# Run and bucket tables of a graph kernel: marks and prefix sums on TensorE for 23 comparisons on VectorE

**Trace summary.** One profiled execution on the slowest core, in us unless ns is written; L12 is line 12 of the kernel. 1 busy time (PEld: TensorE's weight loads), 2 busy tenths in 40 slices (PEclk: granted clock), 3 DMA queues, 4 the chain that ended last, 5 costly groups with the idle time before them and its releaser, 6 DMA issues. The chain is left out here.

```text
span 4455.3 us, 64529 instructions
## 1 busy us (share of the span) xinstructions
PE 3421.9 (77%) x14936; PEld 2553.9 (57%) x14938; DVE 2472.1 (55%) x6037; ACT 1073.4 (24%) x2364; POOL 396.3 (9%) x380
## 2 busy tenths in 40 slices
PE   1879327777666699999899999999999520999910
PEld 0555214444333488888788888788888420666600
DVE  7987889999987677777611111311111451444466
ACT  0421003479999300000000000000000100222222
POOL 1530010000000000000000000000000025000077
PEclk6987559999999799999999999999999655999955
DMA  2001014245556577767577677677777432222222
GB/s 87 1 1 43 15 50 177 115 193 240 245 245 249 197 242 243 244 235 245 212 245 249 242 248 244 236 243 242 248 243 242 160 130 85 63 64 64 64 92 90
DMA packets 197068, 754.25 MB, mean 169 GB/s; under 512 B 22742, under 2 KB 105969, under 8 KB 123123
## 3 DMA queue, kind: packets, MB, share of 16 engines
q1 hardware_dynamic: 163764, 568.99, 37.3%
q10 hardware_dynamic: 22464, 157.36, 8.5%
q0 software_dynamic: 10752, 26.81, 1.8%
HBM read 539.62 MB, written 213.45 MB: 169 GB/s over the span
## 5 line engine op out<-in xcount | busy, mean ns | idle before, releaser
L1081 PE MATMUL psum<-counts_slot,h_hi 128*128 128x512 f32 x3528 | 1111.8, 396 | 31.5 <-DMA counts_slot<-counts 31.5
L1081 PE MATMUL psum<-counts_slot,h_lo 128*128 128x512 f32 x3528 | 1091.6, 391 | 0.0
L932 PE MATMUL psum<-hot_col,hot_lane 128*128 128x512 bf16 x2208 | 579.2, 401 | 250.9 <-DVE hot_col L907 172.9
L1081 PEld LDWEIGHTS psum<-counts_slot,h_hi 128*128 128x128 f32 x3528 | 655.5, 189 | 161.8 <-issue 33.1
L1081 PEld LDWEIGHTS psum<-counts_slot,h_lo 128*128 128x128 f32 x3528 | 665.2, 189 | 141.7
L932 PEld LDWEIGHTS psum<-hot_col,hot_lane 128*128 128x128 bf16 x2208 | 309.0, 145 | 521.4 <-issue 445.0
L907 DVE TENSOR_SCALAR hot_col<-iota_h,step_cols 128x512 bf16<-128x512 f16 x2208 | 607.8, 363 | 0.0
L1250 DVE TENSOR_TENSOR z<-psum,bn_rows 128x256 f32<-128x256 f32 x147 | 62.5, 425 | 778.5 <-PE psum L1108 777.3
L1235 DVE TENSOR_TENSOR bn_rows<-bn_rows,counts_slot 128x512 f32<-128x512 f32 (+1 forms) x624 | 412.5, 661 | 39.5 <-DVE bn_rows L1235 23.1
L957 ACT COPY bucket_tiles<-psum 128x512 f32<-128x512 f32 (+1 forms) x637 | 362.0, 568 | 194.3 <-POOLq L943 177.3
L960 ACT COPY psum<-zeros 128x512 f32<-128x512 f32 x636 | 384.4, 604 | 0.0
(11 more groups left out here) (286 smaller groups left out, 3720.6 us busy)
## 6 DMA issues: line engine op xcount, KB each, us to landing
counts_slot<-counts SPq DMA_DIRECT2D x396, 1024.0 KB, 4.8
counts<-bucket_tiles ACTq DMA_DIRECT2D x132, 1024.0 KB, 3.9
counts_slot<-counts SPq DMA_DIRECT2D x36, 1280.0 KB, 5.4
w<-in_L_ffn_w SPq DMA_DIRECT2D x32, 512.0 KB, 10.2
counts<-bucket_tiles ACTq DMA_DIRECT2D x12, 1280.0 KB, 4.5
slot_rows<-zeros SPq DMA_DIRECT2D x1, 14464.0 KB
slot_x<-slot_rows SPq DMA_DIRECT2D x113, 128.0 KB, 2.0
slot_out<-slot_y SPq DMA_DIRECT2D x113, 128.0 KB, 1.7
```

The source lines that it names most:

```text
L932: nc.tensor.matmul(mem.psum[:, bass.ds(bank, CHUNK)], hot_lane[:, j, :, i], hot_col[:, j, i, :], start=False, stop=False, skip_group_check ...
L1081: last = nc.tensor.matmul(sums_of[parity(n)][a][:, :], form(rows[:, s, a * P:(a + 1) * P]), form(mem.slot[b % SLOTS][:, i * CHUNK:(i + 1) ...
```

**Old kernel.**

| what | value |
| --- | --- |
| time, median of 3 runs (lowest to highest) | 4459.38 us (4457.94 to 4460.94) |
| profiled execution: its time; span of its trace | 4457.04 us; 4455.3 us |
| busy in the span: TensorE, VectorE, ScalarE, GpSimd | 77%, 55%, 24%, 9% |
| mean granted TensorE clock | 0.892 of full speed |
| 585 to 625 us: busy VectorE, TensorE, GpSimd; granted clock | 32.57 us, 7.28 us, 0; 0.59 |
| 730 to 1390 us (building the counts): busy VectorE, TensorE; granted clock | 625.15 us, 468.55 us; 0.98 |
| aggregation matmuls (two groups of 3,528) | 1111.8 us and 1091.6 us |

**Task.**

```python
xn = layernorm(x)                                    # x: (6250, 256) f32
h = xn.at[0].set(mask_embed)
deg = maximum(segment_sum(ones(200000), dst, 6250), 1)[:, None]
for i in range(3):
    agg = segment_sum(h[src], dst, 6250) / deg       # as matrix products with a table of edge counts
    z = agg @ Wl[i] + b[i] + h @ Wr[i]
    z = (z - rmean[i]) * rsqrt(rvar[i] + 1e-5) * gamma[i] + beta[i]
    h = (relu(z) if i != 2 else z) + h
x = x + h + linear_attention(xn)
x = x + moe(layernorm(x))                            # 16 experts, 2 of them per node
```

**Patch.** The table of the runs' end steps is no longer copied to all lanes. Each end step is split into its lane (low 7 bits) and its tile (the bits above), and both are written as one-hot masks. Thirteen small matmuls, one per sort block, add their products in PSUM: a matrix of marks with a count at each step (v = 0) or bucket (v = 1) where runs end. A matmul with a triangular matrix sums the marks along the lanes, one with ones gives the total of each column, and VectorE adds the running sum of the totals. The turning back of the sorted keys on TensorE no longer waits for the comparisons.

```diff
+        lane_hot, tile_hot = sb("run_lane_hot", [P, 2, BLOCKS, P], BF16), sb("run_tile_hot", [P, 2, BLOCKS, STEP_TILES], BF16)
...
+        marks, totals, carry = (sb(n, [P, 2, STEP_TILES], F32) for n in ("run_marks", "run_totals", "run_carry"))
...
 
                 lagged(turn, attention)
                 pe.wait_ge(moved, 2)
-                pe.wait_ge(spread_ready, 1)
-                wide = [d.bitcast(F32) for d in (s_sb[:], d_sb[:])]
-                for v in range(2):
-                    for c in range(0, KEY_COLS, CHUNK):
-                        w = min(CHUNK, KEY_COLS - c)
-                        last = nc.tensor.matmul(mem.psum[:, 2048 * v + c:2048 * v + c + w], ones[:], wide[v][:, c:c + w], start=True, stop=True)
-                last.then_inc(spread_ps, 1)
-
-                pe.wait_ge(counted, 1)
+                for v, n in enumerate((STEP_TILES, BUCKET_TILES)):
+                    pe.wait_ge(spread_ready, v + 1)
+                    for c in range(BLOCKS):
+                        last = nc.tensor.matmul(bank[4 + v][:, 0:n], lane_hot[:, v, c, :], tile_hot[:, v, c, 0:n], start=(c == 0), stop=(c == BLOCKS - 1))
+                    last.then_inc(marks_ps, 1)
+                for v, n in enumerate((STEP_TILES, BUCKET_TILES)):
+                    pe.wait_ge(marks_ready, v + 1)
+                    nc.tensor.matmul(bank[6 + v][:, 0:n], mem.tri, marks[:, v, 0:n], start=True, stop=True)
+                    nc.tensor.matmul(bank[6 + v][:, n:2 * n], ones[:], marks[:, v, 0:n], start=True, stop=True).then_inc(prefix_ps, 1)
+
                 first = 0
                 for g in range(2):
                     for i in range(SORT_BLOCKS[g]):
...
                 step1(nc.vector.scalar_tensor_tensor(out=last_f[:, 0, :], in0=last_f[:, 0, :], scalar=float(TILES), in1=last_f[:, 1, :], op0=ALU.mult, op1=ALU.add))
                 step1(nc.vector.scalar_tensor_tensor(out=spread[:, 1, :], in0=last_f[:, 0, :], scalar=float(BUCKETS - 1), in1=mem.far, op0=ALU.min, op1=ALU.add))
                 step1(nc.vector.tensor_tensor(spread[:, 0, :], spread[:, 1, :], mem.run_no, ALU.add))
-                for v, to in enumerate((s_sb, d_sb)):
-                    last = nc.vector.tensor_tensor(to[:].bitcast(F32).rearrange("p (c e) -> p c e", e=P), mem.ident.rearrange("p (o e) -> p o e", o=1).to_broadcast([P, BLOCKS, P]),
-                                                   spread[:, v, :].rearrange("p (c o) -> p c o", o=1).to_broadcast([P, BLOCKS, P]), ALU.mult)
-                last.then_inc(spread_ready, 1)
+                step1(nc.vector.tensor_copy(spread_i[:], spread[:]))
+                nc.vector.tensor_scalar(digits_i[:, 0], spread_i[:], P - 1, None, ALU.bitwise_and)
+                step1(nc.vector.tensor_scalar(digits_i[:, 1], spread_i[:], 7, None, ALU.logical_shift_right))
+                step1(nc.vector.tensor_copy(digits[:], digits_i[:]))
+                for v, n in enumerate((STEP_TILES, BUCKET_TILES)):
+                    each = lambda k, w: digits[:, k, v, :].rearrange("p (c o) -> p c o", o=1).to_broadcast([P, BLOCKS, w])
+                    count = lambda w: mem.iota[:, 0:w].rearrange("p (o e) -> p o e", o=1).to_broadcast([P, BLOCKS, w])
+                    nc.vector.tensor_tensor(tile_hot[:, v, :, 0:n], count(n), each(1, n), ALU.is_equal)
+                    nc.vector.tensor_tensor(lane_hot[:, v], count(P), each(0, P), ALU.is_equal).then_inc(spread_ready, 1)
+
+                def before(v, n, to):
+
+                    dve.wait_ge(prefix_ps, v + 1)
+                    step1(nc.vector.tensor_copy(totals[:, v, 0:n], bank[6 + v][:, n:2 * n]))
+                    step1(nc.vector.tensor_tensor_scan(carry[:, v, 0:n], ones[:, 0:n], totals[:, v, 0:n], 0.0, ALU.mult, ALU.add))
+                    step1(nc.vector.tensor_tensor(carry[:, v, 0:n], carry[:, v, 0:n], totals[:, v, 0:n], ALU.subtract))
+                    step1(nc.vector.tensor_tensor(to, bank[6 + v][:, 0:n], carry[:, v, 0:n], ALU.add))
 
                 dve.wait_ge(moved, 2)
-                dve.wait_ge(spread_ps, 1)
-                def tally(k, inp, m, op, to, first=0):
-
-                    if k >= 2:
-                        dve.wait_ge(tallied, k - 1)
-                    nc.vector.scalar_tensor_tensor(out=junk[k % 2][:], in0=inp, scalar=mem.step_no[:, m:m + 1], in1=ones_bf[:],
-                                                   op0=op, op1=ALU.mult, accum_out=to[:, first + m:first + m + 1]).then_inc(tallied, 1)
-
-                for m in range(STEP_TILES):
-                    tally(m, mem.psum[:, 0:RUNS], m, ALU.is_lt, run_of)
-                dve.wait_ge(tallied, STEP_TILES)
+                for v, n in enumerate((STEP_TILES, BUCKET_TILES)):
+                    dve.wait_ge(marks_ps, v + 1)
+                    nc.vector.tensor_copy(marks[:, v, 0:n], bank[4 + v][:, 0:n]).then_inc(marks_ready, 1)
+                before(0, STEP_TILES, run_of[:])
                 nc.vector.tensor_copy(run_i[:], run_of[:]).then_inc(runs_ready, 1)
-                for m in range(BUCKET_TILES):
-                    tally(STEP_TILES + m, mem.psum[:, 2048:2048 + RUNS], m, ALU.is_le, table, 2 * STEP_TILES)
-                dve.wait_ge(tallied, STEP_TILES + BUCKET_TILES)
-                dve.sem_inc(counted, 1)
+                before(1, BUCKET_TILES, ends)
+                dve.wait_ge(marks_ready, 2)
+                step1(nc.vector.tensor_tensor(ends, ends, marks[:, 1, 0:BUCKET_TILES], ALU.add))
...
```

More of the change, by code:

```diff
@@ L223, in sort_stage @@
         turned = [mem.psum[:, 1024 * g:1024 * g + widths[g]] for g in range(2)]
-        junk, ones_bf = [sb(f"junk{k}", [P, RUNS], BF16) for k in range(2)], sb("run_ones", [P, RUNS], BF16)
+        lane_hot, tile_hot = sb("run_lane_hot", [P, 2, BLOCKS, P], BF16), sb("run_tile_hot", [P, 2, BLOCKS, STEP_TILES], BF16)
+        same = lane_hot[:].rearrange("p v c e -> p (v c e)")[:, 0:RUNS - EXACT // P]
+        digits_i, digits = sb("spread_digits_i", [P, 2, 2, BLOCKS], I32), sb("spread_digits", [P, 2, 2, BLOCKS], F32)
+        marks, totals, carry = (sb(n, [P, 2, STEP_TILES], F32) for n in ("run_marks", "run_totals", "run_carry"))
         ones = sb("ones_f", [P, P], F32)
         last_i, last_f = sb("last_i", [P, 2, BLOCKS], I32), sb("last_f", [P, 2, BLOCKS], F32)
-        spread = sb("spread", [P, 2, BLOCKS], F32)
+        spread, spread_i = sb("spread", [P, 2, BLOCKS], F32), sb("spread_i", [P, 2, BLOCKS], I32)
         run_of, run_i = sb("run_of", [P, STEP_TILES], F32), sb("run_i", [P, STEP_TILES], I32)
@@ L239, in sort_stage @@
         evicted = [sem(f"evicted_{n}") for n in "ab"]
-        keys_out, spread_ready, spread_ps, runs_ready, table_ready, table_ps, words_ready, words_out = (
-            sem(n) for n in ("keys_out", "spread_ready", "spread_ps", "runs_ready", "table_ready", "table_ps", "words_ready", "words_out"))
+        marks_ps, marks_ready, prefix_ps = sem("marks_ps"), sem("marks_ready"), sem("prefix_ps")
+        keys_out, spread_ready, runs_ready, table_ready, table_ps, words_ready, words_out = (
+            sem(n) for n in ("keys_out", "spread_ready", "runs_ready", "table_ready", "table_ps", "words_ready", "words_out"))
         gathered = [sem(f"gathered_{k}") for k in range(5)]
-        tallied, counted, again_ps, again_out, parts_ready, parts_ps, lanes_out, cols_out = (
-            sem(n) for n in ("runs_tallied", "runs_counted", "sorted_ps", "sorted_out", "parts_ready", "parts_ps", "lanes_out", "cols_out"))
+        counted, again_ps, again_out, parts_ready, parts_ps, lanes_out, cols_out = (
+            sem(n) for n in ("runs_counted", "sorted_ps", "sorted_out", "parts_ready", "parts_ps", "lanes_out", "cols_out"))
         var_in, var_ready, bn_rstd, early_out = sem("bn_var_in"), sem("bn_var_ready"), sem("bn_rstd_ready"), sem("bn_rstd_out")
@@ L342, in _ @@
                 nc.gpsimd.memset(mem.xk[:, FULL, :], 0.0).then_inc(moved, 1)
-                nc.gpsimd.memset(ones_bf[:], 1.0)
                 nc.gpsimd.memset(ones[:], 1.0).then_inc(moved, 1)
@@ L491, in _ @@
                 nc.tensor.transpose(mem.psum[0:2 * STEP_TILES + BUCKET_TILES, 2048 + KEY_COLS:2048 + KEY_COLS + P], table[:], mem.ident).then_inc(table_ps, 1)
-                pe.wait_ge(counted, 2)
+                pe.wait_ge(counted, 1)
                 for i, (m0, n) in enumerate(parts):
@@ L822, in _ @@
                 dve.wait_ge(again_out, 1)
-                step1(nc.vector.tensor_tensor(junk[0][:, 0:RUNS - EXACT // P], mem.psum[:, 0:RUNS - EXACT // P], s_sb[:, 0:RUNS - EXACT // P].bitcast(F32), ALU.is_equal))
-                step1(nc.vector.reduce_max(mem.top[:, 0:1], junk[0][:, 0:RUNS - EXACT // P], X_AXIS))
+                step1(nc.vector.tensor_tensor(same, mem.psum[:, 0:RUNS - EXACT // P], s_sb[:, 0:RUNS - EXACT // P].bitcast(F32), ALU.is_equal))
+                step1(nc.vector.reduce_max(mem.top[:, 0:1], same, X_AXIS))
                 step1(nc.vector.tensor_scalar(mem.top[:, 0:1], mem.top[:, 0:1], float(EXACT), None, ALU.mult))
```

**Outcome.** New time over old: 0.9919, so faster.

The changed kernel took 4424.37 us (median of four runs, 4419.81 to 4429.82) against 4460.16 us (4457.94 to 4465.16) of the kernel before on the same chip: a ratio of 0.9919, 95% interval 0.9902 to 0.9936, so 35.8 us less. The profiled execution has a span of 4423.1 us, 32.2 us less than the 4455.3 us of before.

A forecast was written before the change was run, and what follows sets the result against it. The run table was taken to set the gathers' start, and the last gather the stage's end. Replacing 44.48 us by 9.8 gains 34.7, less 0.7 for overlap: 4459.4 - 34 = 4425.4 us, between 4419 and 4433.

The forecast's parts named there:

- The main cause: Between sort and count tiles: the run table starts the gathers, the last gather ends the stage; 44.48 us becomes 9.8.
- thirteen small matmuls at 2.5 us: On the way to the cast: matmuls for the second mask, 0.19 us each like a weight load; the first thirteen hide.
- Small conversions: In the new way to the cast: four conversions at about 0.2 us each, 0.8 us.
- The four masks: In the new way to the cast: two pairs of one-hot masks, 4.3 us together.
- The two prefix matmuls with the handing over: In the new way to the cast: two prefix matmuls, handing over included, 1.0 us.
- Short VectorE steps and the cast: End of the new way: four short VectorE steps and the cast of the run numbers, 1.2 us.
- Gathers slowed by other work of VectorE: Gather stage: VectorE's mask work now overlaps all gathers, whose latest ones took longer; 0.7 us taken off the gain.
- The rest only shifts: Rest of the kernel: it should only move ahead, giving 4459.4 - 34 = 4425.4 us.
- The feared lower clock in the aggregation: Aggregation matmuls, busy 2,203 us: earlier start leaves TensorE slower, 2% more is 44 us, about 4469 us; chance of slower 0.02.

**Why the prediction was right, and which term of it was off.**

The forecast was 4425.4 us; the kernel took 4424.37 us in place of 4460.16, and 4425.9 us when run again. The mechanism was the one forecast. One term of its sum was mis-sized, so that the gain was forecast about 2 us too low.

**The main cause, as forecast.** The gathers of the edge runs can start only when the run numbers are cast, and the last gathered part sets the end of the stage. The change cut the way from the sorted keys to that cast from 44.48 us to 7.44 us (43.33 to 7.43 in a second pair of traces), and everything behind it moved ahead by as much, but for at most 0.9 us. The old way was 3.7 us for two products of VectorE that lay the table out, 8.6 us in which it waited for TensorE to copy the table to all lanes, and 32.1 us for 18 comparisons and the cast. That the place counts, and not the work taken off VectorE, was shown by putting five comparisons of the old kind back, with results that nothing uses: ahead of the cast the kernel took 4434.45 us, and behind it, beside the gathers, 4424.58 us. So the five comparisons for the bucket ends, which the old kernel did beside the gathers, gave nothing when they went. The gathers also wait for the store of the sorted keys, but that landed 2.5 us after its issue at 582.65 us (first trace of the changed kernel), some 6 us ahead of the end of the cast, so it doesn't set their start in the changed kernel either.

**The step that failed: thirteen small matmuls at 2.5 us.** The second set of thirteen matmuls, that for the bucket ends, lies on the way to the cast (the first runs beside VectorE's masks), and the forecast priced each at 0.19 us, the duration of a weight load of f32 values in the kernel before. From the end of the second lane mask to the end of the second thirteen matmuls it was 0.56 us. The group of the changed kernel (ns: shortest, median, longest; first and last start in us):

```profile
L480 PEld LDWEIGHTS psum<-run_tile_hot,run_lane_hot x26: 104/104/116, 587.0 to 589.2; 128*128 128x128 bf16 x26
L480 PE MATMUL psum<-run_tile_hot,run_lane_hot x26: 167/175/188, 587.1 to 589.3; 128*128 128x18 bf16 x13, 128*128 128x5 bf16 x13
```

One load of these bf16 weights lasts 104 ns, so one after the other they would take 1.4 us and not 2.5; one matmul lasts 175 ns. Yet thirteen of each are done in 0.50 us: (0.50 - 0.175) / 12 is 27 ns from one start to the next. They overlap, and a duration of one is no price of one in a row. This was at a granted clock of 0.50, the 1.2 GHz level, which TensorE had held from 500 us on, with 11.2 us of work in the 86 us up to these matmuls. The Trainium skill ("TensorE: Matmul & The Clock Gate", "Wait — 56ns, not 53.3ns?") states that starts of matmuls never come closer than about 25 ns however few columns they have; the trace agrees, with 27 ns.

**The other terms held.** Small conversions: 0.8 us forecast, 0.77 measured. The four masks: 4.3 and 4.15. The two prefix matmuls with the handing over: 1.0 and 0.92. Short VectorE steps and the cast: 1.2 and 1.04. Together 9.8 us were forecast and 7.44 measured; the gain of the stretch was 37.0 us in place of 34.7. Of the 7.44 us, the second pair of masks (2.03 us) and the second thirteen matmuls (0.56) serve only the bucket ends, which the cast doesn't need; the order of the program puts them ahead of it. What it would give to move them behind the cast was not run.

**Gathers slowed by other work of VectorE: half right.** The forecast took 0.7 us off, as VectorE would now split the gathered keys into lanes and columns beside all of the gathers. It did so beside seven of the 18, and idled between. In the first trace of the changed kernel 0.90 us were lost: the row of gathers took 24.1 us in place of 23.5, and the last part waited 0.3 us longer for its data. In its second trace nothing was lost: the row took 23.5 us, and the last part came 26.71 us after the cast, against 26.72 before.

**The rest only shifts: held.** From the last gathered part to the end it is 3804.1 us in the first traces of both kernels, and between 3801.6 and 3807.5 in the four others. The feared lower clock in the aggregation did not come: its two groups of matmuls are busy 1110.8 and 1090.4 us, 2.2 us less than before.

**Why the time hides the error.** The forecast gain was 34 us. The times give 35.8 us, and 36.1 us in a second set of runs (4461.97 against 4425.9 us); the way to the cast and the gathers together give 36.1 and 36.0 us in the two pairs of traces. The forecast time is only 1.0 us from the measured one because the kernel before, too, took 0.8 us more than the 4459.38 us that the forecast started from, and that is luck. A miss of 2 us is hard to see in any case: the sort ends at another moment in each execution, as the next section but one shows, and single runs of the same kernel lie up to 11 us apart (4456.7 to 4467.9 us for the kernel before). The first profiled pair, with 32.2 us between the spans, would alone have looked like a gain that fell short.

**What to carry to other kernels.**

Look for the value that starts a queue of transfers, and cut the way to it; work beside the transfers is free as long as VectorE idles between their landings: here five comparisons, 9.4 us in all, fitted into 11.3 us of idle time. Counting by comparing every item with every position can be turned into one-hot marks, accumulated by small matmuls, and a prefix sum by a triangular matmul: each item then needs 128 comparisons for its lane and 18 for its tile in place of one with each of the 18 x 128 positions, which is 1,898 elements a lane on VectorE here (the first two masks) in place of 18 x 1,563. Small matmuls in a row are priced by the distance of their starts, not by the duration of one.

**What the runs showed of the hardware that was not expected.**

**The end of the sort moves with TensorE's granted clock.** The code up to there computes the same in all six traces (the changed kernel leaves out one GpSimd memset at its start), and still the last value of the spread came between 580.02 and 588.47 us. The stretch 300 to 480 us (length, busy us of TensorE, weight loads, VectorE, ScalarE and GpSimd, each with its count; then the granted clock, DMA share, GB/s), of the kernel before, the changed one, and the one with five comparisons ahead of the cast:

```profile
300.00:480.00 180.00, 153.29 (x508) 99.24 (x508) 137.82 (x298) 28.52 (x76) 0.00 (x0) 0.71 0.10 36
```

```profile
300.00:480.00 180.00, 158.12 (x500) 101.74 (x501) 136.17 (x294) 28.02 (x75) 0.00 (x0) 0.68 0.09 30
```

```profile
300.00:480.00 180.00, 158.99 (x491) 102.36 (x490) 132.51 (x286) 27.96 (x75) 0.00 (x0) 0.66 0.08 27
```

With a mean of 0.71 between the two levels the spread ended at 580.0 us, with 0.68 at 584.0, with 0.66 at 588.5. The other three traces fall in line: 0.71 and 580.1, 0.69 with 582.6 and 583.4. At a lower clock fewer matmuls (508, 500, 491) and fewer instructions of VectorE (298, 294, 286), the steps of the sort among them, are done by 480 us, though TensorE shows more busy time. VectorE also works on the attention there and waits for its matmuls: 26.6 us in the two traces at 0.71, 29.6 to 30.3 us in the three at 0.68 and 0.69, 32.6 us in the one at 0.66. This is read from six traces; no run set the clock, and none shows why it differs. So a difference of a few us between two single traces is read stage by stage, and not from the spans.

**Gathers are slowed by some work of VectorE and not by other work.** With five comparisons of the old kind put behind the cast of the run numbers, the gathers that ran wholly beside them took 0.94 to 0.96 us, the first one aside (1.17 us, as in every trace); each comparison reads PSUM, one tensor in SBUF and one column of scalars there. Of the gathers that ran beside the splitting of the keys, which reads SBUF alone, most took 1.04 us or more, the slowest here 1.57 (in ns: shortest, median, longest):

```profile
L364 POOL DMA_INDIRECT mix_weights_then_runs<-sorted_keys,run_i x18: 940/944/1565, 588.4 to 610.4; - x18
```

The Trainium skill ("SBUF — State Buffer", "Who interferes with whom") states that an instruction of VectorE with at most one input in SBUF, outside the modes that take both ports, doesn't contend with GpSimd, and that one with two SBUF inputs contends with a GpSimd instruction that reads SBUF. The traces agree in the main: 0.94 us beside the comparisons, and 1.46 us for two gathers of the changed kernel's first trace that began 0.05 us behind the subtraction with two SBUF inputs. In its second trace, one that began 0.04 us behind the same subtraction took 0.95 us, and there the subtraction took 0.77 us in place of 0.69.

**Two executions had slower masks.** In the first trace of the changed kernel, the 2,208 masks of the building stage took 343 to 655 ns each (median 422), and in the first trace of the kernel before 341 to 391 (median 369); the four other traces have 333 to 356, with medians of 335 and 336. The stage was hardly longer for it: 835.5 us from its first mask to the end of its last matmul in the slowest case, against 832.4 to 834.5 in the five other traces. No run here shows what made them slow.
